# Value product of the cross attention on four tiles of 32 array columns instead of two of 64

**Profile.** How to read it: one execution, slowest core, us unless ns; L and a number is a source line. 1 busy time by engine, 2 the same in 40 slices (tenths; PEclk the granted TensorE clock), 3 DMA queues, 4 the chain that set the end, 5 groups by cost and what they waited for, 6 DMA issues and landing times.

```text
span 348.3 us, 5207 instructions
## 1 busy us (share of the span) xinstructions
PE 327.4 (94%) x2002; PEld 275.3 (79%) x2002; DVE 262.7 (75%) x407; ACT 201.7 (58%) x288; POOL 15.6 (4%) x43
## 2 busy tenths in 40 slices
PE   5999999999999898989999798989799999999995
PEld 5878778777777676668876597779699999999993
DVE  2699844653444547876689989768999999999984
ACT  4636634143444526641277689455688787978861
POOL 1200000000010000002000200020000000000000
PEclk9899999999999999999999999999999999999999
DMA  6997301300012200231785479564389999999100
GB/s 200 416 375 260 119 3 30 121 2 1 2 46 76 90 2 0 93 120 40 291 306 195 134 270 381 214 243 179 140 348 360 363 333 387 338 376 379 49 2 30
DMA packets 17544, 63.71 MB, mean 183 GB/s; under 512 B 2128, under 2 KB 2256, under 8 KB 15600
## 3 DMA queue, kind: packets, MB, share of 16 engines
q1 hardware_dynamic: 16832, 61.02, 47.5%
q0 software_dynamic: 688, 2.36, 2.2%
HBM read 63.11 MB, written 0.26 MB: 182 GB/s over the span
## 4 chain that ended last, share of the span: by engine, by line
PE 72%; DVE 19%; issue 3%; ACT 3%; DMA 2%; POOL 0%; SPq 0%; DVEq 0%; ACTq 0%; POOLq 0%
PE proj L1172 11%; PE proj L1174 11%; PE proj L1173 11%; PE pvp L1605 6%; DVE hl L722 5%; PE sps L1172 4%; PE sps L1174 4%; PE sps L1173 4%; PE sps L1294 3%; PE pvp L1316 3%; PE tps L1304 3%; PE pvp L1609 3%; DMA raw<-in_ctx 2%; PE tps L1596 1%; DVE hl L1061 1%
## 5 line engine op out<-in xcount | busy, mean ns | idle before, releaser
L424 ACT ACTIVATE hl<-raw 128x2048 fp32r<-128x2048 f32 (+3 forms) x39 | 55.9, 1432 | 20.6 <-PE proj L1174 10.4
L424 ACT ACTIVATE hl<-area 128x1408 fp32r<-128x1408 f32 (+2 forms) x39 | 52.4, 1372 | 4.7 <-PE tps L1174 4.7
L1172 PE MATMUL proj<-hl 128*128 128x512 f32 x128 | 52.8, 412 | 2.3 <-DVE hl L791 2.3
L1174 PE MATMUL proj<-hl 128*128 128x512 f32 x128 | 50.7, 396 | 0.0
L1173 PE MATMUL proj<-hl 128*128 128x512 f32 x128 | 50.5, 394 | 0.0
L1061 DVE TENSOR_TENSOR hl<-area,hl 128x1408 fp32r<-128x1408 f32 x26 | 42.1, 1618 | 1.2 <-ACT hl L424 1.1
L722 DVE TENSOR_TENSOR hl<-raw,hl 128x2048 fp32r<-128x2048 f32 (+1 forms) x19 | 40.2, 2117 | 3.3 <-ACT hl L424 3.3
L1172 PEld LDWEIGHTS proj<-hl 128*128 128x128 f32 x128 | 24.4, 191 | 8.9 <-DVE hl L791 2.5
L1174 PEld LDWEIGHTS proj<-hl 128*128 128x128 f32 x128 | 24.3, 190 | 5.4
L1173 PEld LDWEIGHTS proj<-hl 128*128 128x128 f32 x128 | 24.5, 192 | 4.5
L1172 PE MATMUL sps<-hl,yTh 128*128 128x352 f32 (+1 forms) x76 | 26.6, 350 | 0.8 <-DVE hl L1061 0.8
(11 more groups left out here) (259 smaller groups left out, 683.8 us busy)
## 6 DMA issues: line engine op xcount, KB each, us to landing
area<-in_w1r SPq DMA_DIRECT2D x12, 704.0 KB, 6.6
area<-in_w3r SPq DMA_DIRECT2D x12, 704.0 KB, 8.0
area<-in_w2r SPq DMA_DIRECT2D x7, 768.0 KB, 5.9
raw<-in_wom SPq DMA_DIRECT2D x4, 1024.0 KB, 4.8
raw<-in_ctx SPq DMA_DIRECT2D x3, 1024.0 KB, 12.2
raw<-in_wqu SPq DMA_DIRECT2D x4, 768.0 KB, 4.3
raw<-in_w2r SPq DMA_DIRECT2D x4, 768.0 KB, 6.0
raw<-in_w1r SPq DMA_DIRECT2D x4, 704.0 KB, 6.7
```

What stands on the lines that cost most here:

```text
L424: return nc.scalar.activation(o, i, ACT.Copy)
L1172: nc.tensor.matmul(o, w[0], m[0], start=start, stop=False)
L1174: return nc.tensor.matmul(o, w[0], m[1], start=False, stop=stop)
```

**Starting point.**

- time, median of 3 (lowest to highest): 350.17 us (349.9 to 350.23)
- profiled execution: its own time, its span: 350.17 us, 348.3 us
- TensorE matmuls busy: 327.4 us, 94%
- TensorE weight loads busy: 275.3 us, 79%
- VectorE busy: 262.7 us, 75%
- ScalarE busy: 201.7 us, 58%
- 80 to 109 us: PE, DVE, ACT busy: 29.00, 12.25, 10.92 us
- 134 to 157 us: PE, DVE, ACT busy: 20.05, 18.55, 14.14 us
- 157 to 168 us: PE, DVE, ACT busy: 10.58, 7.48, 1.58 us
- matmuls of the value product (L1316): 256 records, 80.7 to 156.0 us, median 0.273 us

**Task.**

```python
scores = jnp.einsum('bhnd,bhld->bhnl', q, k) * inv_sqrt_d + mask[:, None]
attn = jax.nn.softmax(scores, axis=-1)
o = jnp.einsum('bhnl,bhld->bhnd', attn, v)
o = o.transpose(0, 2, 1, 3).reshape(B, N, C)
return _w8a8_linear(o, wo, bo)
```

**Patch.** The value product is issued as four matmuls for each block of keys, one per head: 32 columns of weights (the head's features) against the 64 columns of that head's queries, each on its own 32 columns of the array. Before, it was two matmuls, each with 64 columns of weights (a pair's features) against 128 columns (a pair's queries). The result in PSUM is 128 x 64 in place of 128 x 128, so the copy by ScalarE and the transpose back carry half the data. In `attend_out` the inverse row sums are gathered by two reciprocals into a 64-partition tile, and one multiply replaces two.

```diff
-        ot = [tmp[:, P * i:P * (i + 1)] for i in range(2)]
+        ot = [tmp[:, P * i:P * i + S] for i in range(2)]
...
-                copy(ot[i % 2], pvp[:, P * (i % 4):P * (i % 4 + 1)]).then_inc(ot_r, 1)
+                copy(ot[i % 2], pvp[:, S * (i % 4):S * (i % 4 + 1)]).then_inc(ot_r, 1)
...
-                c = slice(b * NPAIR + j0, b * NPAIR + j1)
-                r = slice(16 + b * NPAIR + j0, 16 + b * NPAIR + j1)
                 v.wait_ge(e_done, b * NPAIR + j1)
-                link(nc.vector.reciprocal(rsum[:, r], rsum[:, c]))
+                pairs = lg[0:S, b, :].rearrange("p (j two) -> p j two", two=2)
+                for t in range(2):
+                    nc.vector.reciprocal(pairs[:, j0:j1, t], rsum[S * t:S * (t + 1), b * NPAIR + j0:b * NPAIR + j1]).then_inc(rs_inv, 1)
+                v.wait_ge(rs_inv, 2 * (b + (j0 > 0) + 1))
                 v.wait_ge(ot_mm, b * 4 + j1 // 2)
-                pv4 = misc[:, :].rearrange("p (j two d) -> p j two d", j=NPAIR, two=2)
-                o4 = ob[:, :].rearrange("p (j two d) -> p j two d", j=NPAIR, two=2)
-                for t in range(2):
-                    rr = slice(S * t, S * (t + 1))
-                    nc.vector.tensor_tensor(o4[S * b:S * (b + 1), j0:j1, t, :], pv4[rr, j0:j1, t, :],
-                                            rsum[rr, r].unsqueeze(2).to_broadcast([S, j1 - j0, XD]),
-                                            ALU.mult).then_inc(o_done, 1)
+                c = slice(2 * XD * j0, 2 * XD * j1)
+                nc.vector.tensor_tensor(ob[S * b:S * (b + 1), c].rearrange("p (h d) -> p h d", d=XD),
+                                        misc[0:S, c].rearrange("p (h d) -> p h d", d=XD),
+                                        lg[0:S, b, 2 * j0:2 * j1].unsqueeze(2).to_broadcast([S, 2 * (j1 - j0), XD]),
+                                        ALU.mult).then_inc(o_done, 1)
...
                 for t in range(8):
-                    for h2 in range(2):
-                        last = nc.tensor.matmul(pvp[64 * h2:64 * (h2 + 1), P * g:P * (g + 1)],
-                                                vbuf[b][:, t, P * g + 64 * h2:P * g + 64 * (h2 + 1)],
-                                                ptbuf[h2][:, P * t:P * (t + 1)], start=t == 0, stop=t == 7)
+                    for h in range(4):
+                        d = slice(XD * h, XD * (h + 1))
+                        last = nc.tensor.matmul(pvp[d, S * g:S * (g + 1)], vbuf[b][:, t, P * g + XD * h:P * g + XD * (h + 1)],
+                                                ptbuf[h // 2][:, P * t + S * (h % 2):P * t + S * (h % 2 + 1)],
+                                                start=t == 0, stop=t == 7, tile_position=(0, XD * h))
                 last.then_inc(pv_mm, 1)
...
-                nc.tensor.transpose(misc[:, P * (i % 4):P * (i % 4 + 1)], ot[i % 2], ident[:, :]).then_inc(ot_mm, 1)
+                nc.tensor.transpose(misc[0:S, P * (i % 4):P * (i % 4 + 1)], ot[i % 2], ident[:, :]).then_inc(ot_mm, 1)
```

More of the change, by code:

```diff
@@ L127, in build @@
         small = sb("small", [P, 64])
-        ot = [tmp[:, P * i:P * (i + 1)] for i in range(2)]
+        ot = [tmp[:, P * i:P * i + S] for i in range(2)]
         pick = [small[:, 40 + i:41 + i] for i in range(2)]
-        rsum = sb("rsum", [P, 32])
+        rsum = sb("rsum", [P, 16])
         nmax = sb("nmax", [P, 32])
@@ L188, in build @@
         proj_mm, k_out, v_out = sem("proj_mm"), sem("k_out"), sem("v_out")
-        ot_r, ot_mm = sem("o_transposed_out"), sem("o_back_mm")
+        rs_inv, ot_r, ot_mm = sem("row_sums_inverted"), sem("o_transposed_out"), sem("o_back_mm")
         k_lo, q_hi, w_scaled, pick_set = sem("k_low_out"), sem("q_high"), sem("w_scaled"), sem("pick_set")
@@ L953, in _ @@
             cut = 2 * XD * (NPAIR - 2)
-            v.wait_ge(o_done, 4)
+            v.wait_ge(o_done, 2)
             link(nc.vector.tensor_reduce(small[:, 54:55], ob[:, 0:cut], AX.X, ALU.max, apply_absolute_value=True))
@@ L957, in _ @@
             attend_out(1, NPAIR - 2, NPAIR)
-            v.wait_ge(o_done, 6)
+            v.wait_ge(o_done, 3)
             link(nc.vector.tensor_reduce(small[:, 55:56], ob[:, cut:D], AX.X, ALU.max, apply_absolute_value=True))
@@ L1323, in back @@
                 if i == 4:
+                    pe.wait_ge(o_done, 1)
+                if i == 7:
                     pe.wait_ge(o_done, 2)
-                if i == 7:
-                    pe.wait_ge(o_done, 4)
-                nc.tensor.transpose(misc[:, P * (i % 4):P * (i % 4 + 1)], ot[i % 2], ident[:, :]).then_inc(ot_mm, 1)
+                nc.tensor.transpose(misc[0:S, P * (i % 4):P * (i % 4 + 1)], ot[i % 2], ident[:, :]).then_inc(ot_mm, 1)
             part(16)
```

**Estimate beforehand.** The prediction took TensorE to bound the cross attention: 350.17 - 4.35 (five value products) - 0.2 (output step in the tail) gives about 345.7 us, shaded to 346.0; 8 times in 10 between 344.8 and 350.1 us.

**Effect.** Faster: a run takes 1.4% less time than it did.

| | before | after |
|---|---|---|
| time, median of 4 runs each (lowest to highest) | 350.2 us (349.9 to 351.29) | 345.4 us (345.32 to 345.59) |
| ratio, 95% interval | | 0.9858 (0.984 to 0.9876) |
| span of the profiled execution | 348.3 us | 343.5 us |
| records of the value product | 256 | 512 |
| median duration of such a record | 0.273 us | 0.219 us |

The kernel is 4.8 us faster, and the two profiled spans differ by 4.8 us as well.

A forecast was written before the change was run, and what follows sets the result against it.

The forecast's parts named there:

- steps of 0.055 us: Value product: four tiles stream at once in 16 steps of half the columns; 1.90 us becomes about 1.03, saving 0.87.
- The rival: Value product: issue or successive weight loads bound a step; 0.12 us steps, time 351.0 us; chance of slower 0.09.
- The other rival: Value product: only two tiles run at once, leaving the time at 350.2 us; chance of within 0.2% 0.14.
- the first four products and the last: Products 0 to 3 between queued TensorE work, and the one heading the serial tail: five savings, 4.35 us.
- the three between: Remaining three value products, running during VectorE's score reductions and ScalarE's exponentials: nothing counted for them.
- the output step: Two VectorE multiplies become one, one reciprocal becomes two: about even, in the tail perhaps 0.2 us gained.
- the reciprocals hide under the transpose back: Output step in the tail: reciprocals run during the transpose back, the reason given for perhaps 0.2 us gained.
- the shading: Forecast total: raised from about 345.7 to 346.0 us for steps that don't halve fully.
- Nothing absorbs the shift downstream: After the tail: the shift is kept, as TensorE is 90% busy or more and its progress releases its DMA transfers.

**Why the prediction was right, and where it was off.**

**What bounds a value product.** The prediction read from the kernel before that its two column tiles stream at once, since their passes start 0.01 us apart and the next two 0.11 us later, and that four would do the same in steps of 0.055 us. That is the main cause of the 4.8 us. The product went from 1.90 to 1.03 us, just the estimate. With the new product alone in the kernel before, the time was 345.74 us against 350.05, 4.3 us less; the full change took 345.4. With the same 64 passes ordered so that two tiles are neighbours it took 1.73 us and the kernel 348.54 us; ordered one tile after the other, 3.11 us and 358.92 us. Matmuls, columns and bytes of the product are the same in the full change and in these two reorderings, so what pays is the number of tiles that stream together. The Trainium skill, TensorEngine Tiling (Array Packing), section Tiling Modes, says that tiles operate independently and load weights and multiply in parallel; the trace agrees, with four passes in a step of 0.05 to 0.06 us.

**Issue and weight loads as a bound.** The rival had each step held by twice the instructions or by weight loads in a row, and 351.0 us. The product holds 64 weight loads and 64 passes in 1.03 us. When the tiles run one after the other, a step with one pass and one weight load in it still takes 0.05 to 0.06 us, as long as a step with four, so issue does not set it. The width of the weights does not either: before, the 24 passes of filler matmuls (their results are not used) behind the last product have 128 columns of weights and 128 columns to stream, and they follow one another after 0.11 us (24 in 2.84 us, less the 0.27 us of the last), the same step as the product before with 64 columns of weights. That leaves the columns streamed, 128 before and 64 after. The other rival, that only two tiles run at once, had 350.2 us; four passes begin within one step.

**Which products count.** The prediction took the first four products and the last, 0.87 us each, and nothing for the three between, which run while VectorE reduces scores and ScalarE takes exponentials. The marks bear out the first four: 0.09 us at product 0 (no part of the change) has grown to 3.61 us behind product 3. They also bear out that the three between are free as products: with the product alone in the kernel, the way from ScalarE's key copy at product 4 to product 7 took 20.77 us, against 20.79 before. In the full change it took 20.50. The 0.3 us between come from the rest of the change, which the prediction set at nothing here. It called the output step, two multiplies to one and one reciprocal to two, "about even"; but VectorE has work queued without a gap there, and the step and the next reduction together came 0.20 us shorter than with the product alone, of which 0.12 us is unexplained. About 0.05 us more comes between the exponentials and the transposes behind them, where ScalarE's copy of the narrower result took 0.20 us in place of 0.26.

**The tail.** The step that failed is "the reciprocals hide under the transpose back". The last product was to give 0.87 us and the output step 0.2 us, 1.07 us in all; measured is 0.84. The product did its part: its transposed result begins 1.81 us after the product's start in place of 2.67. Before, VectorE then sat idle for 0.89 us until that result was there, and its one reciprocal of 0.15 us was done by the start of that wait. After, the result ends at 152.51 us, just as VectorE finishes its copy of the scale row. The wait is gone, and the reciprocals, now two in 0.34 us, stand on the path: the multiply starts 0.31 us behind the end of the transposed result, where it was 0.11 us before (157.27 to 157.38 us). That costs 0.20 us. The single multiply and the maximum behind it win back 0.19 us (the multiply takes 0.28 us where two took 0.48).

Two other kernels bear this out. With the product alone, and so with one reciprocal, the multiply followed the transposed result after 0.12 us and the tail was 0.85 us shorter than before, as much as in the full change. With the same passes ordered in pairs, the last product took 1.79 us and VectorE still waited 0.51 us; there the two reciprocals did hide, and the tail was 0.35 us shorter than before, of which the product gave 0.18.

A second limit lies close by. The chain of waits names the twelve filler matmuls (24 passes) ahead of the next transposes. They start only when VectorE has copied the scale row (TensorE's weight load waits 0.35 us for it) and run to 155.53 us, within 0.1 us of the end of VectorE's last quantising step. So even with the reciprocals hidden, these transposes could not have started 0.2 us earlier; no run moved the fillers.

**The sum.** Forecast were 4.55 us from rows, shaded to 4.2 for steps that might not halve fully. (350.17 less 4.55 is 345.6 us; the prediction wrote 345.7.) The steps did halve fully, so the shading was wrong by itself. Measured: 3.52 from products 0 to 3, 0.29 from the middle, 0.84 from the tail, 0.09 from before the change acts and 0.03 behind it, 4.8 us. The middle's surplus of 0.29 us and the tail's shortfall of 0.23 nearly cancel, and part of the closeness is luck for that reason.

**Nothing absorbs the shift downstream.** That held: 4.74 us at the last quantising step, 4.77 us at the last addition to `x`, 185 us later. The reason given, that TensorE is 90% busy or more to the end, is not quite so: in the last 28 us before the change it was busy for 24.06 us, 86%.

**What to carry to other kernels.**

Loop over the tiles innermost: here small matmuls on separate column tiles streamed together where they stood next to each other in the program, or within about three steps (1.03, 1.73 or 3.11 us for the same 64 passes by their order alone). Distances from start to start tell how many stream at once; durations of records don't, since they hold the pipeline's length. When the last producer of a serial tail gets faster, look at the consumer's idle time just before it (here 0.89 us): here the product's 0.86 us just used that up, and the reciprocals that had been hidden came onto the path. Look at the other engines too: a second chain, here the fillers, may end within 0.1 us of the first.

**What the runs showed of the hardware.**

TensorE starts matmuls out of program order when they go to different column tiles. Run one tile after the other, with all sixteen matmuls of two heads ahead of those of the next, the next head's first pass started at 82.29 us and three records of the head before it at 82.34, 82.39 and 82.45 us. It reached about three steps ahead, with one tile at a time and with two, some 0.2 us at each seam (1.73 us for a product in place of an estimated 1.93 with one seam, 3.11 in place of 3.7 with three), and no further. The Trainium skill, TensorE: Matmul & The Clock Gate, section The mechanism, has matmuls start and end strictly in program order; these two runs differ from that for starts on different column tiles, and the measurement decides.

An f32 matmul stands in the records as two passes, each with its own weight load: 16 matmuls of 128 columns are 32 records, and 32 of 64 columns are 64. On two tiles of 64 columns or four of 32, a pass of 128 columns takes a step of 0.11 us and one of 64 columns 0.055 us. On the whole array, with 128 columns of weights, a pass of 128 columns takes a step of 0.11 us too.
